# Reordering the last tile's turn of a fused state-space and expert kernel: expert blocks first, three banks for the last down-projections

**Profile.** How to read it: one execution, slowest core, us unless ns; L and a number is a source line. 1 busy time by engine, 2 the same in 40 slices (tenths; PEclk the granted TensorE clock), 3 DMA queues, 4 the chain that set the end, 5 groups by cost and what they waited for, 6 DMA issues and landing times.

```text
span 269.0 us, 7214 instructions
## 1 busy us (share of the span) xinstructions
PE 242.5 (90%) x2095; PEld 213.6 (79%) x2098; DVE 216.7 (81%) x589; ACT 146.8 (55%) x496; POOL 203.4 (76%) x276
## 2 busy tenths in 40 slices
PE   1999998899999999999999999999999999997500
PEld 0867965589998999899889989998999899896300
DVE  4867999969698988887898879698987978887345
ACT  1757998685546473646455574636554636532043
POOL 8747998948888888886897878689887877846400
PEclk9999999999999999999999999999999999999955
DMA  6550699675877899779788997888889899940195
GB/s 162 176 157 4 218 323 271 179 205 153 245 230 245 274 271 291 242 243 288 247 242 246 300 275 232 260 282 261 202 239 304 281 270 261 265 140 12 46 291 161
DMA packets 68278, 60.48 MB, mean 225 GB/s; under 512 B 6544, under 2 KB 52240, under 8 KB 68240
## 3 DMA queue, kind: packets, MB, share of 16 engines
q1 hardware_dynamic: 65680, 54.78, 67.9%
q0 software_dynamic: 2560, 5.25, 6.7%
HBM read 55.22 MB, written 4.78 MB: 223 GB/s over the span
## 4 chain that ended last, share of the span: by engine, by line
PE 74%; DVE 10%; POOL 5%; issue 3%; DMA 3%; ACT 3%; SPq 1%; POOLq 0%; ACTq 0%; DVEq 0%
PE bank L937 20%; PE bank L982 11%; PE bank L932 6%; PE bank L878 6%; PE bank L870 4%; PE bank L905 3%; PE bank L818 3%; PE bank L978 3%; PE bank L860 2%; PE bank L848 2%; PE bank L823 2%; PE bank L896 2%; PE bank L914 2%; DMA decay<-res_dram 2%; PE bank L923 2%
## 5 line engine op out<-in xcount | busy, mean ns | idle before, releaser
L937 PE MATMUL bank<-blkT,w_up 128*128 128x128 f32 x512 | 63.1, 276 | 1.0 <-issue 0.4
L937 PEld LDWEIGHTS bank<-blkT,w_up 128*128 128x128 f32 x512 | 60.0, 192 | 1.6 <-ACT blkT L1179 0.6
L659 POOL DMA_INDIRECT res_dram<-xrow,sidx x40 | 41.3, 1032 | 14.6 <-DVE xrow L1519 7.4
L610 POOL DMA_INDIRECT blk<-xn_dram,gidx x40 | 42.8, 1071 | 8.1 <-issue 7.2
L982 PE MATMUL bank<-w,xrow 128*128 128x128 f32 x256 | 34.8, 279 | 2.0 <-DVE xrow L1506 2.0
L982 PEld LDWEIGHTS bank<-w,xrow 128*128 128x128 f32 x256 | 31.1, 192 | 3.3 <-DVE xrow L1491 2.1
L1185 ACT ACTIVATE xrow<-bank 128x512 f32<-128x512 f32 x40 | 24.3, 607 | 15.4 <-PE bank L937 11.2
L1491 DVE TENSOR_TENSOR xrow<-xrow,bank 128x512 f32<-128x512 f32 x40 | 27.1, 678 | 1.8 <-PE bank L937 1.8
L1417 DVE SCALAR_TENSOR_TENSOR kq<-sd,rms,bias_kq 128x512 f32<-128x512 f32 x32 | 22.7, 750 | 5.8 <-issue 5.1
L652 POOL TENSOR_TENSOR rstd<-mv,mhalf 128x1 f32<-128x1 f32 x40 | 22.9, 572 | 3.7 <-DVE mv L1503 3.1
L1179 ACT ACTIVATE blkT<-bank 128x128 f32<-128x128 f32 x40 | 11.4, 285 | 24.3 <-PE bank L923 24.3
(11 more groups left out here) (248 smaller groups left out, 610.8 us busy)
## 6 DMA issues: line engine op xcount, KB each, us to landing
w_up<-in_L_ffn_W_dram SPq DMA_DIRECT2D x96, 256.0 KB
w<-in_L_ffn_W_dram SPq DMA_DIRECT2D x48, 256.0 KB, 4.3
e_row<-e_dram SPq DMA_DIRECT2D x12, 256.0 KB, 4.7
decay<-l_dram SPq DMA_DIRECT2D x4, 512.0 KB, 5.7
gam<-in_L_ffn_gamma_dram SPq DMA_DIRECT2D x32, 64.0 KB
shift_y<-in_L_ffn_beta_dram SPq DMA_DIRECT2D x32, 64.0 KB
acc<-in_L_attn_u_dram SPq DMA_DIRECT2D x4, 256.0 KB, 3.8
xn_dram<-xrow SPq DMA_DIRECT2D x4, 256.0 KB, 5.5
```

The source lines that it names most:

```text
L610: g.indirect_dma_start(out=blk[:, b % SLOTS, :], out_offset=None, in_=xn_dram, in_offset=bass.IndirectOffsetOnAxis(ap=gidx[:, entry(b):ent ...
L659: g.indirect_dma_start(out=res_dram, in_=res[:, b % HALF, :], in_offset=None, out_offset=bass.IndirectOffsetOnAxis(ap=sidx[:, entry(b):ent ...
L937: last = m(bank[out][:, c * P:(c + 1) * P], w_up[:, u % SETS, n, c * P:(c + 1) * P], blkT[:, b % 2, :], start=True, stop=True)
```

**Old kernel.**

- median of 3 runs: 271.66 us
- the profiled execution: 270.72 us, span 269.0 us
- PE busy: 242.5 us (90%)
- DVE busy: 216.7 us (81%)
- POOL busy: 203.4 us (76%)
- granted TensorE clock, 200 to 248 us: 1.00 of full speed
- PE busy in 241 to 248 us, in 248 to 256.4 us: 5.03 us, 4.23 us
- DMA in 237.7 to 238.3 us: a lull: 70, then 5 GB/s
- end: last DVE addition starts 265.94, span ends 269.0

**Reference program.**

```python
xn = _layernorm(x)
x = x + sequence_layer(xn) + experts(xn)

# sequence layer, cut: K, Q rotated by theta; scores in chunks; a state goes from chunk to chunk
S1 = einsum('bcihn,bcjhn->bcijh', Qc, Kc) * g1c * decay
...
y_inter = einsum('bcihn,bcih,bchpn->bcihp', Qc, exp(ell), Hprevs)
y = (y_intra + y_inter) + D * x
out = (y * silu(z)) @ W_out

# experts, cut: each row goes to its two best
h = silu(xf @ W1[e]) * (xf @ W3[e])
y = h @ W2[e]
y = (y - mu) * rsqrt(var + EPS) * gamma[e] + beta[e]
out = out + combine[:, e:e + 1] * y
```

**Patch.** The last turn with a tile gets an order of its own on four engines (`finale`), and turn 16 falls away. The results of the down-projections of blocks 38 and 39 go to banks 6 and 5 in place of bank 7, and their centred rows to free slots of `blk` in place of `yc`. Mean, variance and root get two slots, so that a norm waits for the root of two blocks before. In the diff, `LAST` is block 37; the common `iteration` of each engine keeps its order for turns 1 to 14, and its lines are left out.

```diff
--- before.py
+++ after.py
@@ -157,8 +157,8 @@
         yc = rows_end[:, 3 * F + HALF * DM:3 * F + (HALF + 1) * DM]
         hT = sb("hT", [P, F])
         st6 = sb("st6", [P, 6])
-        mv = sb("mv", [P, 2])
-        rstd = sb("rstd", [P, 1])
+        mv = sb("mv", [P, 2, 2])
+        rstd = sb("rstd", [P, 2])
         flat_sd = sd[:, :, :].rearrange("p h i -> p (h i)")
@@ -313,6 +313,15 @@
         def q_bank(t):
             return bank[4] if t > 0 and t % 2 == 0 else bank[3]
+        LAST = NB - 3
+        def y_bank(b):
+            return bank[{LAST + 1: 6, LAST + 2: 5}.get(b, 7)]
+        def y_rows(b):
+            return yc if b <= LAST else blk[:, (b - 4) % SLOTS, :]
         block = ctx.enter_context(nc.Block())
         def bc(ap, n, k):
@@ -648,8 +657,9 @@
                 if not exists(b):
                     return
                 pool.wait_ge(f["ve_ready"], b + 1)
-                again(pool, f["res_ready"], b)
-                g.tensor_tensor(rstd[:, :], mv[:, 1:2], mhalf[:, 0:1], ALU.pow).then_inc(f["rstd_ready"], 1)
+                again(pool, f["res_ready"], b - 1)
+                g.tensor_tensor(rstd[:, b % 2:b % 2 + 1], mv[:, b % 2, 1:2], mhalf[:, 0:1], ALU.pow)\
+                    .then_inc(f["rstd_ready"], 1)
             def store(b):
@@ -688,31 +698,48 @@
                 weigh_q(1)
                 store(1)
+            def finale(t):
+                finish(LAST - 2)
+                rms_pow(t)
+                store(LAST - 2)
+                finish(LAST - 1)
+                rot_sine(t)
+                store(LAST - 1)
+                finish(LAST)
+                finish(LAST + 1)
+                store(LAST)
+                finish(LAST + 2)
+                store(LAST + 1)
+                store(LAST + 2)
+                weigh_q(t)
             def iteration(t, first, second, blocks):
...
             weave(iteration)
         @block.tensor
@@ -967,7 +994,8 @@
                 pe.wait_ge(f["hm_ready"], b + 1)
                 for u in sets(b):
                     pe.wait_ge(w2_in[u % SETS], 16 * nth(u, SETS))
-                again(pe, f["yc_ready"], b)
+                if b <= LAST:
+                    again(pe, f["yc_ready"], b)
                 if b == 0:
                     pe.wait_ge(theta_ready, CUT.index(2) + 1)
                 if mixed(b):
@@ -975,11 +1003,11 @@
                 for c in range(FC):
                     if mixed(b):
                         for k, u in enumerate(sets(b)):
-                            last = m(bank[7][k * H:(k + 1) * H, 0:DM], hT[:, c * P + k * H:c * P + (k + 1) * H],
+                            last = m(y_bank(b)[k * H:(k + 1) * H, 0:DM], hT[:, c * P + k * H:c * P + (k + 1) * H],
                                      w2[:, u % SETS, c, :], start=(c == 0), stop=(c == FC - 1))
                     else:
                         u = sets(b)[0]
-                        last = m(bank[7][:, 0:DM], hm[:, b % 2, c * P:(c + 1) * P], w2[:, u % SETS, c, :],
+                        last = m(y_bank(b)[:, 0:DM], hm[:, b % 2, c * P:(c + 1) * P], w2[:, u % SETS, c, :],
                                  start=(c == 0), stop=(c == FC - 1))
                 last.then_inc(f["y_psum"], 1)
@@ -1000,48 +1028,64 @@
                 state_product(0)
                 turn_q(0)
+            def finale(t):
+                project_x(t)
+                project_bc(t)
+                rise(LAST)
+                down(LAST - 1)
+                turn_block(LAST + 2)
+                rise(LAST + 1)
+                turn_h(LAST)
+                rise(LAST + 2)
+                down(LAST)
+                down(LAST + 1)
+                down(LAST + 2)
+                scores(t - 1)
+                project_out(t - 2)
+                inter(t - 1)
+                intra(t - 1)
+                turn_k(t)
+                turn_q(t)
+                project_out(t - 1)
+                scores(t)
+                inter(t)
+                intra(t)
+                project_out(t)
             def iteration(t, first, second, blocks):
...
             weave(iteration)
         @block.scalar
@@ -1206,37 +1250,50 @@
                 gates(0)
                 out_kq(0)
+            def finale(t):
+                sines(t)
+                squares(t)
+                out_block(LAST + 1)
+                silu(LAST)
+                move_x(t)
+                out_block(LAST + 2)
+                silu(LAST + 1)
+                gates(t)
+                out_h(LAST)
+                silu(LAST + 2)
+                out_kq(t)
             def iteration(t, first, second, blocks):
...
             weave(iteration)
@@ -1487,7 +1544,10 @@
                     return
                 dve.wait_ge(f["h3_psum"], b + 1)
                 dve.wait_ge(f["gl_ready"], b + 1)
-                again(dve, f["y_psum"], b - 1)
+                if b == LAST + 2:
+                    dve.wait_ge(f["turned_psum"], mixes(b))
+                else:
+                    again(dve, f["y_psum"], b - 1)
                 tt(hm[:, b % 2, :], gl, bank[5][:, :], ALU.mult).then_inc(f["hm_ready"], 1)
             def norm_y(b):
@@ -1495,15 +1555,16 @@
                 if not exists(b):
                     return
                 dve.wait_ge(f["y_psum"], b + 1)
-                v.bn_stats(st6[:, :], bank[7][:, 0:DM]).then_inc(f["st_ready"], 1)
+                v.bn_stats(st6[:, :], y_bank(b)[:, 0:DM]).then_inc(f["st_ready"], 1)
                 dve.wait_ge(f["st_ready"], b + 1)
-                again(dve, f["rstd_ready"], b)
-                v.bn_aggr(mv[:, :], st6[:, :]).then_inc(f["mv_ready"], 1)
+                again(dve, f["rstd_ready"], b - 1)
+                v.bn_aggr(mv[:, b % 2, :], st6[:, :]).then_inc(f["mv_ready"], 1)
                 dve.wait_ge(f["mv_ready"], b + 1)
-                ts(mv[:, 1:2], mv[:, 1:2], EPS, None, ALU.add).then_inc(f["ve_ready"], 1)
-                again(dve, f["res_ready"], b)
+                ts(mv[:, b % 2, 1:2], mv[:, b % 2, 1:2], EPS, None, ALU.add).then_inc(f["ve_ready"], 1)
+                if b <= LAST:
+                    again(dve, f["res_ready"], b)
                 dve.wait_ge(gam_in[b % SLOTS], gammas(b))
-                stt(yc[:, :], bank[7][:, 0:DM], mv[:, 0:1], gam[:, b % SLOTS, :],
+                stt(y_rows(b), y_bank(b)[:, 0:DM], mv[:, b % 2, 0:1], gam[:, b % SLOTS, :],
                     ALU.subtract, ALU.mult).then_inc(f["yc_ready"], 1)
@@ -1516,7 +1577,7 @@
                 dve.wait_ge(f["yc_ready"], b + 1)
                 if exists(old):
                     dve.wait_ge(res_out[old % SLOTS], 16 * nth(old, SLOTS))
-                stt(res[:, b % HALF, :], yc, rstd[:, 0:1], shift_y[:, b % SLOTS, :], ALU.mult, ALU.add)\
+                stt(res[:, b % HALF, :], y_rows(b), rstd[:, b % 2:b % 2 + 1], shift_y[:, b % SLOTS, :], ALU.mult, ALU.add)\
                     .then_inc(f["res_ready"], 1)
             def begin():
@@ -1538,52 +1599,71 @@
                 diagonal(0)
                 diagonal(1)
+            def finale(t):
+                norm_y(LAST - 2)
+                mean_square(t)
+                weigh_bc(t)
+                shift_block(LAST - 2)
+                product(LAST)
+                norm_y(LAST - 1)
+                norm_kq(t)
+                product(LAST + 1)
+                shift_block(LAST - 1)
+                rot_cosine(t)
+                product(LAST + 2)
+                rotate(t)
+                norm_y(LAST)
+                norm_y(LAST + 1)
+                shift_block(LAST)
+                norm_y(LAST + 2)
+                shift_block(LAST + 1)
+                shift_block(LAST + 2)
+                add_out(t - 2)
+                mask(t - 1)
+                gate_y(t - 1)
+                fade(t - 1)
+                carry(t - 1)
+                add_out(t - 1)
+                mask(t)
+                gate_y(t)
+                add_out(t)
             def iteration(t, first, second, blocks):
...
@@ -1602,7 +1682,6 @@
                 dve.wait_ge(second_ready, q + 1)
                 both = acc[:, p0:p1, :].rearrange("p t d -> p (t d)")
                 tt(both, both, d[:, T + p0 * DM:T + p1 * DM], ALU.add).then_inc(fin_ready, 1)
-            add_out(NT - 1)
             for q in range(NBATCH):
                 add_results(q)
```

More of the change, by code:

```diff
@@ L696, in iteration @@
                     return
-                if first:
-                    rms_pow(t)
+                if t == NT - 1:
+                    finale(t)
+                    return
+                if not first:
+                    return
+                rms_pow(t)
                 finish(b0 - 2)
                 gather(b0 + LEAD)
-                if first:
-                    rot_sine(t)
+                rot_sine(t)
                 if t % 2 == 0:
@@ L706, in iteration @@
                 finish(b1 - 2)
-                if t + 1 < NT:
-                    square_own(t + 1)
+                square_own(t + 1)
                 gather(b1 + LEAD)
@@ L713, in iteration @@
```

(74 more changed lines are left out.)

**Forecast.** The end was taken to hang on the block results, with GpSimd's roots and stores becoming the limit after the change. Sum: 271.66 - 4.1 (earlier last store) + 0.4 (handoffs) = 267.9 us, range 266.8 to 269.6.

**Effect.** Run time went down by 1.5%.

The changed kernel took 267.88 us (median of 4 runs, 266.48 to 268.03) against 271.61 us before in the same comparison, a ratio of 0.985 with a 95% interval of 0.9815 to 0.9885. Timed again later, it took 267.92 us (267.41 to 268.26) against 271.49 us, a ratio of 0.9869 (0.9848 to 0.989). The kernel is 3.6 to 3.7 us faster.

A forecast was written before the change was run, and what follows sets the result against it.

The forecast's parts named there:

- What bounds the end: Last turn: the end hangs on block results (last store 251.48, first combination 258.38, end 269.0 us), not on the sequence layer.
- Order and banks together: TensorE, last turn: up 37, down 36, up 38, turn of h, up 39, then three down-projections without a wait between.
- The last weights: Last block's up weights, last turn: not in the way, by the lull in the transfers at 238 us.
- The size of the shift: Last down-projection starts about 242.5 instead of 247.43 us; last store 247.4 instead of 251.48, 4.1 us earlier.
- Its terms: TensorE from 233.0 us: 1.95 + 1.06 + 0.3 + 1.95 + 0.6 + 1.95 + 1.1 + 1.06 + 1.06.
- The stretch behind it: GpSimd limits: three roots of 0.57, three stores of 1.03, interleaved with VectorE's norms; block 37's y 241.2, last store 247.4 us.
- The sequence layer: After the last shift, about 246.4 us: about 8 us in series, ending near 254.5, within 0.3 of the other path.
- The way to the other side: Sequence layer's serial chain takes 12 us instead of 8, VectorE combines at 258.5 as before: 271.8 us; slower: 0.04.
- handoffs: Handoffs left out of the last turn's steps cost some tenths more; 0.4 us added to the sum.

**Why the prediction came out as it did.**

The prediction was 267.9 us with a range of 266.8 to 269.6; the kernel took 267.88 us, and 267.92 us when timed again. The total was met more closely than its terms, and that is in part luck.

**The main cause.** The change makes the kernel faster because the last expert block's results are stored earlier. It takes both the new order, which has the last three blocks' work ahead of the rest of the sequence layer, and the three banks, which let the down-projections follow each other without waiting for the norms. In the traces the last store starts at 248.64 instead of 251.48 us, 3.28 us earlier when counted from the start of the last turn. The end follows it: in eight traces the span ended 17.2 to 18.0 us after the last store began, while that store moved over 5.7 us. With the last queries weighed in front of the last two stores, the last store slipped to 253.06 us and the kernel took 273.47 us, although the sequence layer's last addition started 0.8 us earlier than in the changed kernel.

**What bounds the end: right.** The prediction put the end on the chain of stores, loads and combinations and gave the sequence layer's last addition 4.3 us of slack before the change. The changed kernel's chain of waits runs over GpSimd's roots and stores and the loads.

**Order and banks together: right, and both are needed.** The prediction took away the wait for the one bank and moved the blocks forward in one sum. With the three banks in the old order the kernel took 271.27 us against 271.3 for the kernel before: in the trace the last down-projection came 0.89 us earlier, but GpSimd issued the store before it until 250.3 us and took up the last root only then. With the new order and one bank it took 270.51 us, with an interval that reaches from 1.2 us faster than before to 0.9 us slower; TensorE waited 1.41 and 1.15 us for the norms. Only both bring 267.9 us.

**The last weights: wrong.** The prediction said that the last block's up weights were not in the way, from a lull in the transfers at 238 us in the trace before. They had indeed landed there, at 238.06 us, with the up-projection that needs them at 242.62. The prediction took this one landing as fixed and put no term for it into the sum. But with their issue in its usual place, SyncE issued the weights 0.9 to 2.6 us after the start of the turn, depending on the trace, and they landed 4.6 to 5.4 us after their issue. In the changed kernel they landed at 239.58 us, TensorE stood idle for 0.92 us, and the last up-projection started at 239.67. In five traces with the new order it started 0.09 us after these weights had landed, every time. With the weights issued ahead they landed at 237.02 us, the gap was gone, and the last store came 0.83 us earlier in the trace. The term lies between 0.05 and 1.1 us; the median didn't show it (268.0 us with the weights ahead).

**The size of the shift: 4.1 us was too much.** The last down-projection was forecast to start at 242.5 us and started at 243.64; the last store was put at 247.4 and started at 248.64. Two errors of the sum stand against each other. Its terms, added from 233.0 us, give 242.97 for this start (they total 11.03 us, of which 1.06 are the last down-projection itself), not 242.5. And they are the full lengths of rows that overlap in the trace: from the first of the three up-projections to the last down-projection, the terms give 9.97 us, while the kernel with the weights issued ahead took 9.14 us (232.89 to 242.03). So the stated 242.5, or 9.5 us, was nearer to what TensorE needs than its own terms, by luck. The changed kernel took 10.26 us (233.38 to 243.64), about 1.1 of them the wait for the weights, and its first up-projection of these three started at 233.38 instead of 233.0; together these make the last down-projection 1.1 us late. The stretch behind it was sized well: from the y of block 37 to the last store 6.2 us were forecast (241.2 to 247.4), and 5.9 us measured (242.7 to 248.64), with three roots, three stores and the norms between them as described.

**The sequence layer: right.** Forecast were about 8 us in series, from the last block's last step on VectorE to an end at 254.5; measured were 8.4 us, from 247.34 to 255.75. It delays VectorE's first combination by 0.7 us at most, and the second waits 0.57 us for its loads anyway. With the last addition moved behind the first combination, the kernel took 267.9 us, the same. The way to the other side that the prediction named, a chain of 12 us in the sequence layer, didn't come about.

**Why the total still fits.** The prediction took 4.1 us off and put 0.4 back for handoffs, which leaves 3.7. Trace against trace, the time from the start of the last turn to the end fell by 3.2 us (37.07 to 33.83), and the whole span by 2.8, since the changed kernel's trace reached the turn 0.44 us later. Median against median the fall is 3.7 and, timed again, 3.6 us. The profiled execution before took 270.72 us, 0.94 below its median, and that after 267.90 us, at its median. So the last turn gave 3.2 us in these traces where 3.7 were forecast. The other 0.3 to 0.5 us of the fall of the medians are scatter or lie ahead of this turn; no run shows which, and that the total agrees to 0.1 us is luck.

What stays open: with the new order and one bank the executions scattered from 269.45 (the profiled one) to 272.79 us, with one at 274.46. So the share of the banks is 1.5 to 1.9 us by traces and 2.6 us by medians (270.51 to 267.92), and that of the order 1.8 us by traces and 0.8 by medians. The order's share also holds the end of a collision between VectorE and GpSimd, told of below, which no run takes apart.

**What to carry to other kernels.**

At the end of a kernel, find the one instruction from which the end follows at a fixed distance (here the last store, 17.2 to 18.0 us before the end in eight traces) and order every engine for it; what has slack goes behind. Move that instruction on purpose, once, to see whether the end goes with it. An order and the buffers that let it run are one change: here neither the banks alone (no gain) nor the order alone (0.8 us by medians, not told from nothing by its interval; 1.8 us by the last store counted from the turn) gave what both did. That data landed in time in one trace doesn't say that it will when its reader comes 3 us earlier: compare the landing with the new time of need, and look at how issue and landing vary from trace to trace.

**What the runs showed of the hardware.**

GpSimd held VectorE up where both read SBUF. In the kernel before, the shift of block 37 took 1.35 us beside GpSimd's weighing of the queries, where the same operation alone takes 0.35. The timeline of before:

```profile
244.39 1.26 POOL L644 TENSOR_TENSOR qs<-kqT,e_row 128x512 f32<-128x512 f32 x1
...
244.45 1.35 DVE L1519 SCALAR_TENSOR_TENSOR xrow<-xrow,rstd,shift_y 128x128 f32<-128x128 f32 x1 [0.47 <-POOL rstd L652]
245.72 0.67 DVE L1491 TENSOR_TENSOR xrow<-xrow,bank 128x512 f32<-128x512 f32 x1
```

The shift ends with the weighing, and the last block's product stands behind it. The Trainium skill, "SBUF — State Buffer", section "Who interferes with whom", says that a VectorE instruction with two SBUF inputs contends with a GpSimd instruction that reads SBUF, and that the issue order decides which of the two is blocked. The trace agrees: the shift started 0.06 us after the weighing and ran until 0.15 us past its end, while the weighing, at 1.26 us, was no longer than the one at 219.81 (1.29). The change takes this collision out, since the last queries are weighed behind the stores; that was not in the prediction, and no run isolates its share. In the changed kernel a step of VectorE's rotation runs into GpSimd's in the same way, 0.95 us at 239.70 against 0.41 in the trace before, but VectorE waits 0.74 us for TensorE behind it, so nothing is lost by it there.

The issue of an up weight on SyncE has a median of 0.34 to 0.37 us in the eight traces, but 5 to 9 of the 96 issues in each took over 0.5 us, up to 2.06. One of them lay between 230 and 232.1 us in seven of the eight, among the issues for the last two blocks, with 0.58 to 1.64 us; in the eighth, that of the kernel before, the longest of these four took 0.39. The issue rows of the changed kernel's timeline, the second issue of block 38's pair and then block 39's two:

```profile
231.00 1.64 SPq L442 DMA_DIRECT2D w_up<-in_L_ffn_W_dram  x1
...
234.94 0.81 SPq L442 DMA_DIRECT2D w_up<-in_L_ffn_W_dram  x2
```

Block 39's pair comes 1.52 us later than in the trace before (233.42). The slow issue is not the whole reason: SyncE began the pair of block 38 at 230.57 instead of 229.58 us, 0.99 us later, and from there to block 39's pair it took 4.37 instead of 3.84 us. What makes an issue slow no run shows.
